# Layer 0's jobs set two to five steps behind what they need, attention's period −3 among the experts' units, and one sum in every third slot instead of every second

**Profile.** One profiled execution on the slowest core, in us unless ns is written; L12 is line 12 of the kernel. 1 busy time (PEld: TensorE's weight loads), 2 busy tenths in 40 slices (PEclk: granted clock), 3 DMA queues, 4 the chain that ended last, 5 costly groups with the idle time before them and its releaser, 6 DMA issues.

```text
span 1533.1 us, 30537 instructions
## 1 busy us (share of the span) xinstructions
PE 1227.6 (80%) x11648; PEld 738.9 (48%) x11648; DVE 950.3 (62%) x2273; ACT 734.5 (48%) x1244; POOL 665.0 (43%) x1058
## 2 busy tenths in 40 slices
PE   5676687577546888999999989899999988898882
PEld 2444466456212444555555555455555545555542
DVE  5556543344455777777777677777776866757510
ACT  3333343223223266666656555565665645654440
POOL 2443423473662424544536345364463532443411
PEclk8867799889655689999999889999999988999976
DMA  8800334466110000010110101101011010111011
GB/s 325 331 18 14 98 104 139 142 180 193 40 30 9 8 10 20 21 38 7 42 31 13 42 4 40 31 14 42 4 41 31 14 42 3 41 40 25 14 34 36
DMA packets 69928, 88.50 MB, mean 58 GB/s; under 512 B 22510, under 2 KB 54424, under 8 KB 66200
## 3 DMA queue, kind: packets, MB, share of 16 engines
q1 hardware_dynamic: 65688, 78.16, 17.8%
q0 software_dynamic: 4096, 8.40, 1.9%
HBM read 53.08 MB, written 32.24 MB: 56 GB/s over the span
## 4 chain that ended last, share of the span: by engine, by line
PE 39%; DVE 25%; POOL 12%; ACT 7%; issue 7%; SPq 6%; DMA 4%; DVEq 0%; ACTq 0%; POOLq 0%
PE ps L1636 17%; DVE mneg_e L1459 7%; PE ps L1714 7%; PE ps L834 5%; PE ps L1737 3%; POOL gathered L542 3%; SPq L1098 3%; DVE mneg_l L1459 2%; SPq L1094 2%; PE ps L930 2%; POOL by_expert L525 1%; PE ps L943 1%; POOL rstd L468 1%; DMA sums_l<-o_l 1%; SPq L1116 1%
## 5 line engine op out<-in xcount | busy, mean ns | idle before, releaser
L1305 ACT ACTIVATE probs<-ps 128x1024 f32<-128x1024 f32 x384 | 389.9, 1024 | 247.5 <-PE ps L1636 246.5
L1459 DVE TENSOR_REDUCE mneg_e<-ps 128x2 f32<-128x512 f32 x512 | 336.4, 684 | 66.2 <-PE ps L1636 63.1
L1636 PE MATMUL ps<-k_high,q_high 32*128 32x256 f16 x1024 | 162.1, 283 | 45.7 <-DVE mneg_e L1459 36.5
L1459 DVE TENSOR_REDUCE mneg_l<-ps 128x2 f32<-128x512 f32 x256 | 167.7, 681 | 45.9 <-PE ps L1636 44.4
L1714 PE MATMUL ps<-probs,v_e 128*32 128x256 f32 x2048 | 140.4, 393 | 6.8 <-ACT v_e L1330 4.7
L1636 PE MATMUL ps<-q_high,k_high 32*128 32x256 f16 x1024 | 141.9, 277 | 3.8 <-ACT probs L1305 3.4
L1636 PE MATMUL ps<-q_low,k_high 32*128 32x256 f16 x1024 | 141.2, 274 | 0.0
L1636 PE MATMUL ps<-q_high,k_low 32*128 32x256 f16 x1024 | 140.3, 273 | 0.0
L525 POOL DMA_INDIRECT by_expert<-x_all,places x64 | 62.9, 983 | 138.0 <-DVE places L775 122.6
L1636 PE MATMUL ps<-kT,qT 32*128 32x256 f16 x512 | 78.0, 292 | 42.6 <-DVE mneg_l L1459 24.5
L1258 POOL TENSOR_TENSOR on_e<-o_e,on_e 128x512 f32<-128x512 f32 x64 | 80.5, 1272 | 65.9 <-DMA on_e<-scratch_e 65.9
(11 more groups left out here) (239 smaller groups left out, 2519.8 us busy)
## 6 DMA issues: line engine op xcount, KB each, us to landing
by_expert<-expert_w SPq DMA_DIRECT2D x12, 1536.0 KB, 14.6
on_e<-scratch_e SPq DMA_DIRECT2D x64, 256.0 KB, 4.9
expert_w<-in_expert_w SPq DMA_DIRECT2D x48, 321.0 KB, 3.5
tokens<-by_expert SPq DMA_DIRECT2D x48, 128.0 KB, 2.6
by_expert<-y_tokens SPq DMA_DIRECT2D x48, 128.0 KB, 1.9
on_l<-scratch_l SPq DMA_DIRECT2D x128, 32.0 KB, 1.8
sums_l<-o_l SPq DMA_DIRECT2D x128, 2.0 KB, 1.8
q_high<-shiftT_e SPq DMA_DIRECT2D x128, 2.0 KB
```

What stands on the lines that cost most here:

```text
L1305: act.activation(probs[:, probs_slot(r, i)].rearrange("p j s -> p (j s)"), s_banks(i).rearrange("p j s -> p (j s)"), ACT.Exp, scale=0.5 if ...
L1459: v.tensor_reduce(to, tiles(max_bank(k)), axis=AX, op=ALU.max, negate=True).then_inc(kind.max_used, 1)
L1636: return pe.matmul(o, l, r, start=start, stop=stop)
```

**Old kernel.**

| | us |
|---|---|
| median of 3 runs | 1539.3 (1531.07 to 1543.37) |
| the profiled execution | 1534.84 |
| its span from first to last instruction | 1533.1 |
| mean granted TensorE clock | 0.870 of full |

**Computes.**

```python
# layer 0, part 1 (per sequence): a scan over tokens, then an MLP
normed = rms(x); kv = (normed @ Wk.T) * (normed @ Wv.T); r = sigmoid(normed @ Wr.T)
state, wkv = ew * state + kv, state + eu * kv          # over the tokens
x = x + mixer_scale * (r * wkv) @ Wo.T
h = leaky_relu(rms(x) @ Wfc.T, 0.5);  x = x + mlp_scale * (h * h @ Wmlp.T)
# layer 0, part 2: 8 experts, each token goes to the 2 with the largest softmax
probs = softmax(x @ Wg);  shares of the top 2, normalised
out = sum over the two of share * (relu(x @ W1[e] + b1[e]) @ W2[e] + b2[e])
# layer 1, part 1: attention, 16 heads of 8, q and k with an RMS norm
# layer 1, part 2: 4 experts, each an attention over the tokens routed to it (top 2)
```

**Modification.** It does four things.

- The steps in `AT` are spread: a chunk's jobs from `x_squares` to the last `scatter` cover 107 steps instead of 50, still with a new chunk every 16 steps. Neighbouring jobs that hang on each other now stand 2 to 5 steps apart (a few stand closer), where most stood one step apart.
- So that more chunks can be in flight, `mlp` and `x3T` write into bank 2 and `ranks` into bank 3 (both shared with the experts), `x1T` into bank 7, and `xx` is written over the chunk's `x_all` instead of a buffer of its own. New waits: `x1n` for the transposes of the chunk before, `h_fc` for the chunk's predecessor in `mlp`; one wait (`xx` for `mlp_used`) goes. POOL's constants (`routing_constants`) move from step −20 to −60.
- Group 0's experts stand at steps 64, 69, 74, 80, ... 122 (three to a round), with units n = 11 and 12 behind the last step. Before they stood at steps 57, 61, 66, ... 111, with only n = 12 behind.
- Period −3 moves in among group 1's units, which now carry eight slots each. The wait for the stored outputs, and `v_e`, move to the start of period −2. Group 1's sums begin in period −2, with one item in every third slot. Buffers are placed anew in memory so that this is possible.

```diff
 AT = {
-    "x_squares": -46, "x_rstd": -45, "xn": -43, "xT": -42, "xT_copy": -41, "kv_mm": -40, "k_copy": -39, "r_mm": -39,
...
-    "x3T": -12, "x3T_copy": -11, "logits": -10, "largest": -9, "exp": -8, "first": -7, "second": -6, "shares": -5,
-    "ranks": -4, "places": -3, "scatter": (-2, -1, 2, 4),
+    "x_squares": -96, "x_rstd": -93, "xn": -90, "xT": -87, "xT_copy": -85, "kv_mm": -83, "k_copy": -81, "r_mm": -81,
...
+    "x3T": -18, "x3T_copy": -16, "logits": -14, "largest": -12, "exp": -10, "first": -8, "second": -6, "shares": -5,
+    "ranks": -4, "places": -1, "scatter": (2, 5, 8, 11),
 }
-FIRST_PERIOD, EARLY_PERIODS = -6, -3
+FIRST_PERIOD, EARLY_PERIODS, FIRST_SCORES = -6, -3, -2
...
-            experts_at = [57 + 9 * n // 2 for n in range(UNITS + 1)]
+            experts_at = [STEPS * c + i for c in range(GROUP_CHUNKS, CHUNKS) for i in (0, 5, 10)]
...
-            yield "experts", 0, n
-            prepared = [("attention", r, i) for r in range(FIRST_PERIOD, EARLY_PERIODS) for i in range(SLOTS)]
+            for n in range(n, UNITS + 1):
+                yield "experts", 0, n
+            prepared = [("attention", r, i) for r in range(FIRST_PERIOD, FIRST_SCORES) for i in range(SLOTS)]
...
-            for r in range(EARLY_PERIODS, B + 2):
+            for r in range(FIRST_SCORES, B + 2):
                 for i in range(SLOTS):
                     yield "attention", r, i
-                    if i % 2:
+                    if i % 3 == 2:
                         yield from itertools.islice(rest, 1)
...
-                        if k > 0:
-                            pool.wait_ge(z.mlp_used, k)
-                        pool.tensor_tensor(xx[:], x1_sb[:], rows(x_all, k), ALU.add).then_inc(z.xx_ready, 1)
+                        pool.tensor_tensor(rows(x_all, k), x1_sb[:], rows(x_all, k), ALU.add).then_inc(z.xx_ready, 1)
...
                     for k in due(u, AT["x1n"]):
                         v.wait_ge(z.x1_rstd, k + 1)
+                        if k > 0:
+                            v.wait_ge(z.x1T_ps, k)
...
-                        take(7, z.mlp_used, k + 1)
+                        take(2, z.mlp_used, k + 1)
                         pe.wait_ge(z.hfc_ready, FC * (k + 1))
...
-                    if (r, i) == (EARLY_PERIODS, 0):
+                    if (r, i) == (FIRST_SCORES, 0):
                         for n in range(2):
                             v.wait_ge(ex.stored[n], DMA * PAIR * UNITS)
```

More of the change, by code:

```diff
@@ L33 @@
 AT = {
[L34 to L39 removed]
+    "x_squares": -96, "x_rstd": -93, "xn": -90, "xT": -87, "xT_copy": -85, "kv_mm": -83, "k_copy": -81, "r_mm": -81,
+    "gate": -79, "scan": -79, "wkv": -78, "mixT": -76, "mix_mm": -74, "x1": -72, "x1_squares": -70, "x1_rstd": -67,
+    "xx": -65, "x1n": -64, "x1T": -52, "x1T_copy": -50, "fc": (-47, -44, -41, -38), "half": (-45, -42, -39, -36),
+    "leaky": (-43, -40, -37, -34), "h_fc": (-41, -38, -35, -32), "mlp": -30, "x3_sums": -27, "x3_rstd": -23, "x3": -21,
+    "x3T": -18, "x3T_copy": -16, "logits": -14, "largest": -12, "exp": -10, "first": -8, "second": -6, "shares": -5,
+    "ranks": -4, "places": -1, "scatter": (2, 5, 8, 11),
 }
@@ L597, in slot @@
                         for k in due(u, AT["h_fc"][f]):
+                            if k > 0 and f == 0:
+                                act.wait_ge(z.mlp_ps, k)
                             act.wait_ge(z.leaky_ready, FC * k + f + 1)
@@ L732, in slot @@
                         v.wait_ge(z.xx_ready, k + 1)
-                        v.tensor_tensor(tmp[:], tiles(x1, CT), xx[:], ALU.add).then_inc(z.mlp_used, 1)
+                        v.tensor_tensor(tmp[:], tiles(out_bank, CT), rows(x_all, k), ALU.add).then_inc(z.mlp_used, 1)
                         v.wait_ge(z.mlp_used, k + 1)
@@ L867, in slot @@
                     for k in due(u, AT["x1T"]):
-                        take(6, z.x1T_ready, k + 1)
+                        take(7, z.x1T_ready, k + 1)
                         pe.wait_ge(z.x1n_ready, k + 1)
-                        transposes(x0, xn[:, 1]).then_inc(z.x1T_ps, 1)
+                        transposes(x1, xn[:, 1]).then_inc(z.x1T_ps, 1)
                     for f in range(FC):
@@ L878, in slot @@
                             mm((x1, x0)[f % 2], wfc[:, f * P:(f + 1) * P], x1T[:]).then_inc(z.fc_ps, 1)
-                    for k in due(u, AT["mlp"]):
-                        if k == 0:
-                            pe.wait_ge(set_up, 4)
-                        take(7, z.mlp_used, k + 1)
-                        pe.wait_ge(z.hfc_ready, FC * (k + 1))
-                        for t in range(CT):
-                            for f in range(FC):
-                                last = mm(x1[:, t * D:(t + 1) * D], h_fc[:, f, t * P:(t + 1) * P], wmlp[:, f, :],
-                                          start=f == 0, stop=f == FC - 1)
-                        last.then_inc(z.mlp_ps, 1)
-                    for k in due(u, AT["x3T"]):
-                        take(5, z.x3T_ready, k + 1)
-                        pe.wait_ge(z.x3_ready, k + 1)
-                        transposes(b5, rows(x_all, k)).then_inc(z.x3T_ps, 1)
                     for k in due(u, AT["logits"]):
@@ L898, in slot @@
                         last.then_inc(z.logit_ps, 1)
+                    for k in due(u, AT["mlp"]):
+                        if k == 0:
+                            pe.wait_ge(set_up, 4)
+                        take(2, z.mlp_used, k + 1)
+                        pe.wait_ge(z.hfc_ready, FC * (k + 1))
+                        for t in range(CT):
+                            for f in range(FC):
+                                last = mm(out_bank[:, t * D:(t + 1) * D], h_fc[:, f, t * P:(t + 1) * P], wmlp[:, f, :],
+                                          start=f == 0, stop=f == FC - 1)
+                        last.then_inc(z.mlp_ps, 1)
+                    for k in due(u, AT["x3T"]):
+                        take(2, z.x3T_ready, k + 1)
+                        pe.wait_ge(z.x3_ready, k + 1)
+                        transposes(out_bank, rows(x_all, k)).then_inc(z.x3T_ps, 1)
                     for k in due(u, AT["ranks"]):
```

42 lines of the change are left out of this document (23 added, 19 removed).

**Forecast.** Layer 0 was taken as bound by a ring of short waits between neighbouring jobs, not an engine's work. Terms −32 −29 +9 = −52 gave 1483 for the profiled execution, so 1487 us predicted, range 1455 to 1516.

**Outcome.** The kernel now needs 4.0% less time.

The changed kernel takes 1472.4 us (median of 4 runs, 1468.78 to 1479.86) beside 1535.2 us (1521.71 to 1543.37) for the kernel before on the same chip: a ratio of 0.960, 95% interval 0.953 to 0.967. A second series on another chip gave 1471.1 us and 0.956 (0.952 to 0.959). The profiled execution has a span of 1467.0 us against 1533.1, 66.1 less.

A forecast was written before the change was run, and what follows sets the result against it.

The forecast's parts named there:

- PE's clock rises: Rival in layer 0: shorter waits keep PE at the upper clock, rounds take 19 to 20 us, total 1463; chance 0.20.
- Layer 0: Layer 0 and group 0's experts: group 1's first product at 271 instead of 303, −32 us (bounds −60 and +15).
- The experts' stretch: From step 64: twelve expert paces 66 us, rest of layer 0 20, shared-bank waits 6; 92 us, so 265.
- the fill: Layer 0's rounds before the full ones: first two together 24 us, the next at 12, 15, 19 and 21.
- PE's work leads: Full rounds of layer 0: PE's 21.0 us is the limit ahead of DVE's 16.9 and POOL's some 15; round 23 us.
- if PE's work itself shrinks: Full rounds of layer 0: condition for the lower bound of 19 us, where 23 us was estimated.
- The ring survives: Rival in layer 0: single buffers and banks keep rounds at 30 us, total 1547; chance 0.05.
- Period −3: Period −3 among group 1's units: some 18 us remain instead of 46.9, −29 us (bounds −37 and −17).
- The rival by which period −3 gains nothing: Group 1: period −3 costs as much among the units as alone, −29 + 9 becomes about −5, total 1502; chance 0.10.
- The sums: Group 1's sums: period −2 +1, period −1 +6, period 0 +2; together +9 us (−4 to +26).
- one chunk's multiply-adds: Period 0: these land on a DVE busy 45.8 of 61 us and cost +2 us (0 to +6).
- Port conflicts: Rival: DVE and POOL block each other, layer 0 loses up to 15 us, sums cost 18, total 1511; chance 0.13.

The follow-up runs named there:

- layer0_alone: The changed kernel with period −3 and group 1's sums put back as in the kernel before: 1484.8 us, ratio 0.963.
- Experiments 3 to 6: Kernel before with 28 more PE products a round 1533.7 us, or scatters later 1540.9; changed kernel with early jobs at old distances 1480.5, or those products 1465.4.
- experiment 7: Changed kernel again, 1471.1 us; with group 1's sums in every second slot, 1470.3 us; with group 0's sums two instead of three a unit, 1460.5 us.
- experiment 4: Kernel before with a chunk's four scatters at steps 2, 5, 8, 11 and group 0's experts seven steps later: 1540.9 us, ratio 0.999.

**Why the prediction was right, and where its sizes were off.**

1472.4 us lies in the range of 1455 to 1516 and is 15 us under the 1487 predicted. The direction and the mechanism held: latency between neighbouring jobs was the bound, and distance shortened the round. The sum had −52; the traces gave −66. The 14 us between them are −19 on layer 0, +8 on period −3, +4 on the sums and −6.5 in a stretch that the change doesn't touch, so the errors partly cancel, and that the whole is so near is in part luck. It is nearer to the 1463 of the rival "PE's clock rises" than to the forecast.

**Layer 0: −32 forecast, −51 measured.** The term's parts can be checked one by one. The experts' stretch was put at 92 us and took 92 (153.7 to 246.0); the gap before group 1 at 6 us and took 6.07. (That the 92 is made up as the forecast had it, of 66, 20 and 6, no run shows.) All 19 us of error lie ahead of the experts, whose first product comes at 153.73 where 173 stood. The copies of `x3T` start at 63.24, 83.18, 100.44, 118.32, 134.96 and 149.79 us. The first stood at 24 + 12 + 15 + 19 = 70 in the forecast, so the fill was 7 us shorter; the five intervals are 19.9, 17.3, 17.9, 16.6 and 14.8 where 21, 23, 23, 19 and 17 stood, 16 us less; behind the last copy, where nothing stood, 4 us pass, in which PE waits for the experts' tokens. The step that failed is "PE's work leads", with 21.0 us of it a round: those 21.0 us were measured at a granted clock of 0.72, and the same 78 products took 14.04 at 1.00. This is the rival "PE's clock rises" in its mechanism; alone, with everything else of the forecast, it gave 1463. It had 19 to 20 us for a round with DVE as the bound; measured are 17.25 and 18.46, under the 20 to 26 that the forecast named as its sign and under its lower bound of 19, "if PE's work itself shrinks". Also, the parts into which the forecast splits PE's 21.0 us for the fill add up to 22.7. The size isn't firm either: up to group 1's start the order is the same in seven traces (the changed kernel, layer0_alone and those with other sums), and group 1 starts in them at 246.5 to 254.0 us, so the term is −49 to −57.

Experiments 3 to 6 say how the two causes stand to each other. A higher clock in the old order gave 3 us a round; the spread of the later half alone gave 9, with the clock rising to 0.85 to 0.92 with it; the spread of the rest gave 4. No run has the new banks at the old distances, so what of these 9 us the banks give, without the distance, stays open. And PE doesn't lead even now: 2.5 us more of work on it cost nothing. The round is the length of its chain through three queues, and most pieces of that chain on PE are shorter at the upper clock. The Trainium skill (TensorE: Matmul & The Clock Gate, "What's actually happening") says that activity lifts the clock, and this case's rounds agree: the same work in less time was at 1.00, and with added work in the old order at 0.81.

**The ring survives**, the slower side: it had the decision at rounds of 29 us. It did survive, in the chain above, but at 17 us.

**Period −3: −29 forecast, −21.4 measured** in the whole and −26.2 alone, within the bounds of −37 and −17. The forecast's own parts, 11, 2 to 3 and 6, add up to 19 or 20 and not to the 18 that it took, so 1 to 2 us of the miss are in the adding. On POOL the first half of group 1 moved as a block, as said (55.9 us; 54.4 before). On PE it did not: the eighth of the twelve units gets its tokens 60.4 us behind group 1's start where it was 48.9 before, behind the wait of 11.7 us for `qkv` that the forecast didn't see and that experiment 7 reduced to 4.6. So the second half, with work left over from the first, took 53.1 us up to the end of the last output instead of 35.3, +17.9 where 13 to 14 were put. The granted clock in it was 0.82 where it had been 1.00, and the last output alone took 3.59 us for what took 2.00. Behind the last output stand 6.3 us (361.14 to 367.42) where 6 were estimated, 4.04 of them PE's wait for the transfer of `qT`. The rival by which period −3 gains nothing is out.

**The sums: +9 forecast, +13 measured.** Period −2 +4.1 (+1 forecast), period −1 +2.8 (+6), period 0 +6.0 (+2). Each is in its bounds, the last at the edge of it. The step that was mis-sized there is "one chunk's multiply-adds" in period 0: DVE is busy 53.5 of 63.9 us instead of 44.0 of 57.9, and PE's waits for DVE's `mneg_e` rise from 3.8 to 6.6 us. It isn't a matter of one execution: period 0 takes 57.4 to 60.0 us in the six traces with the sums in every second slot, and 63.9 to 65.3 in the eight with every third.

**Port conflicts.** The rival's price was doubled groups of four on DVE in most heavy rounds. Before the change one group a round was doubled, the four `xn`, 1.88 or 1.89 us each time and on the chain. In the changed kernel `xn` takes 0.84, and of 13 such groups between 60 and 150 us one is doubled (a second took 1.33 us where 0.9 is usual): the four `x_all` of `x3`, beside POOL's addition of `xx` (1.26 us at 96.94). The same group a round later, with no addition beside it:

```profile
96.11 2.17 DVE L747 TENSOR_SCALAR x_all<-tmp,mv,rstd 128x128 f32<-128x128 f32 x4
...
113.37 1.11 DVE L747 TENSOR_SCALAR x_all<-tmp,mv,rstd 128x128 f32<-128x128 f32 x4
```

The second trace of the changed kernel has it the same way, 2.17 us at 96.61 and 1.10 at 113.86. So the slowdown costs DVE some 1 us once, and not on the chain: the rival is out for layer 0, the spread having made such meetings fewer and not more. For the sums, where the rival had 18 us, no run tells a conflict from DVE's added work.

**What stays open** is 10 us or more in any comparison of two traces here. From period 1 on no edit touches anything, and DVE has the same 1343 instructions in all fourteen traces, yet that stretch took 927.7 to 950.4 us, at granted clocks of 0.93 in the two shortest (927.7 and 929.1) and 0.91 in the longest. PE's busy time goes with it by and large, 810 to 830 us for the same products. Why one execution gets more clock there than another isn't settled.

**What to carry to other kernels.**

Where a round is a ring of one-step waits, take the busy time of each engine at the clock that it will have when the waits are gone, not at the one the slow round had: here 14.0 us of PE instead of 21.0. Spread all neighbours, since moving one job (experiment 4) only hands the wait to the next. After work is moved into an idle stretch, look for the first in-order wait in front of it: the long wait for `qkv` came when preparation moved up behind sums that lay thickly ahead of it, and one number gave back 10 us. And follow moved work to where it lands: the thin spread of the sums is paid in period 0, a period later than one looks.

**What the hardware showed that was not expected.**

Adding 28 products of 128x128 a round made the old kernel's round 3 us shorter (30.4 to 27.47 us, clock 0.72 to 0.81), and cost the new one nothing (17.25 us with 14.04 or with 16.55 us of PE's work). The same four instructions of DVE took 1.11 us, or 2.17 with POOL's addition of 128x512 beside them. And 940 us of the same work in the same order varied by 2.4% (927.7 to 950.4 us) from trace to trace, with the granted clock at 0.93 in the shortest and 0.91 in the longest.
